# Expert rows read from the end by their count: 17 fills instead of 41, and the sums' weights ordered among the experts

**Profiler page.** One profiled execution on the slowest core, in us unless ns is written; L12 is line 12 of the kernel. 1 busy time (PEld: TensorE's weight loads), 2 busy tenths in 40 slices (PEclk: granted clock), 3 DMA queues, 4 the chain that ended last, 5 costly groups with the idle time before them and its releaser, 6 DMA issues.

```text
span 887.5 us, 13643 instructions
## 1 busy us (share of the span) xinstructions
PE 559.2 (63%) x4004; PEld 433.6 (49%) x4004; DVE 534.1 (60%) x1425; ACT 421.9 (48%) x869; POOL 367.0 (41%) x416
## 2 busy tenths in 40 slices
PE   0275748667878887877410876687878786994000
PEld 0153435445545554554200866677777676884000
DVE  3643637656667567665786755555555555663588
ACT  5043637554656555555200756655655555674000
POOL 7411212644444334334564254455545454566000
PEclk9997979886888778787755899989879988898555
DMA  5998988995655546541224475555566555751786
GB/s 116 251 233 192 261 205 222 261 273 132 141 142 142 129 128 136 143 170 66 75 95 127 153 238 192 188 186 188 186 198 200 192 184 189 223 171 69 290 328 234
DMA packets 68881, 160.88 MB, mean 181 GB/s; under 512 B 12441, under 2 KB 32943, under 8 KB 66784
## 3 DMA queue, kind: packets, MB, share of 16 engines
q1 hardware_dynamic: 47024, 98.75, 38.7%
q0 software_dynamic: 19632, 59.43, 22.4%
q10 hardware_dynamic: 2176, 2.10, 0.7%
HBM read 90.34 MB, written 74.07 MB: 185 GB/s over the span
## 4 chain that ended last, share of the span: by engine, by line
PE 37%; DVE 15%; ACT 12%; issue 10%; DMA 9%; another core or an unknown queue 8%; SPq 6%; POOL 2%; ACTq 0%; DVEq 0%; POOLq 0%
PE SC L1405 9%; PE ST L1253 7%; PE OX L1270 6%; PE ST L1417 5%; DVE OT L1022 3%; DMA ACC<-y_rows 3%; SPq L429 3%; ACT PE_T L1180 3%; DVE MX L731 3%; ACT PE_T L1086 3%; PE SC L1235 3%; DVE PICK L818 3%; PE OX L1417 2%; DMA KP<-k_scr 2%
## 5 line engine op out<-in xcount | busy, mean ns | idle before, releaser
L731 DVE TENSOR_REDUCE MX<-SC 128x4 f32<-128x1024 f32 x128 | 154.6, 1216 | 133.3 <-PE SC L1235 96.1
L1086 ACT ACTIVATE PE_T<-ST 128x512 f32<-128x512 f32 x256 | 140.6, 597 | 184.1 <-PE ST L1253 134.3
L671 POOL DMA_INDIRECT y_rows<-PE_T,IDXE x128 | 127.0, 992 | 164.7 <-ACT PE_T L1180 114.3
L627 POOL DMA_INDIRECT x_rows<-XN,IDX x128 | 125.0, 977 | 75.8 <-DVE IDX L788 41.2
L1253 PE MATMUL ST<-QC,KP 128*128 128x256 f32 x512 | 123.9, 363 | 32.5 <-issue 15.9
L1405 PE MATMUL SC<-XTP,WP 128*128 128x320 f32 x768 | 135.7, 330 | 0.0
L1253 PEld LDWEIGHTS ST<-QC,KP 128*128 128x128 f32 x512 | 87.3, 227 | 82.5 <-issue 38.6
L1405 PEld LDWEIGHTS SC<-XTP,WP 128*128 128x128 f32 x768 | 126.7, 209 | 0.1
L1235 PE MATMUL SC<-KP,QC 32*128 32x256 f32 x512 | 61.9, 350 | 99.1 <-issue 36.8
L1235 PEld LDWEIGHTS SC<-KP,QC 32*128 32x128 f32 x512 | 42.1, 215 | 114.8 <-issue 82.9
L957 DVE TENSOR_TENSOR PE_T<-SC,PE_T 128x320 f32<-128x320 f32 x64 | 31.5, 492 | 110.8 <-ACT PE_T L1162 94.1
(11 more groups left out here) (135 smaller groups left out, 800.2 us busy)
## 6 DMA issues: line engine op xcount, KB each, us to landing
W<-experts_dram SPq DMA_DIRECT2D x64, 384.0 KB
x_rows<-FILL POOLq DMA_DIRECT2D x40, 576.0 KB, 10.4
XE<-x_rows SPq DMA_DIRECT2D x64, 288.0 KB
ACC<-y_rows SPq DMA_DIRECT2D x16, 1024.0 KB, 7.2
QC<-q_scr SPq DMA_DIRECT2D x64, 128.0 KB
X<-x_rows SPq DMA_DIRECT2D x32, 144.0 KB
k_scr<-KS SPq DMA_DIRECT2D x16, 256.0 KB
q_scr<-QS SPq DMA_DIRECT2D x16, 256.0 KB, 5.0
```

The lines of the kernel that those rows point to most:

```text
L627: pool.indirect_dma_start(x_rows, bass.IndirectOffsetOnAxis(ap=IDX[:, rows, k:k + 1], axis=0), XN2[:, rows, :], None).then_inc(dispatched[ ...
L671: pool.indirect_dma_start(y_rows, bass.IndirectOffsetOnAxis(ap=IDXE[:, n % YS, j:j + 1], axis=0), Y[:, n % YS, j, :], None, bounds_check=T ...
L731: nc.vector.tensor_reduce(MX[:, u // 4].rearrange("p r (j g) -> p j r g", j=2)[:, :, :, group(u) % 4], SC[:, u % 2, :, :].rearrange("p j ( ...
L1086: nc.scalar.activation(PE_T[:, h % EXP_RING, :], ST[:, j, :], ACT.Exp, scale=SCALE).then_inc(exp_done, 1)
```

**Timings so far.**

| what | value |
|---|---|
| median of 3 runs | 881.79 us (879.36 to 907.23) |
| profiled execution: its own time | 889.3 us |
| profiled execution: span | 887.5 us, 13643 instructions |
| busy PE, DVE, ACT, POOL (share of the span) | 559.2 us (63%), 534.1 us (60%), 421.9 us (48%), 367.0 us (41%) |
| DMA moved | 160.88 MB, mean 181 GB/s |
| chain that ended last | PE 37%, DVE 15%, ACT 12%, DMA 9%, SP's queue 6% |
| stages, from the timeline | turns 0 to 15 start at 26.6 and end at 408.6 us, drain until 481.5, first expert at 488.05, last y_rows at 822, end 887.5 |

**Computes.**

```python
x = x + jnp.tanh(g_xattn[0]) * _L0_xattn_ref(_layernorm(x, axis=-1), ctx_2048, ctx_2048)
x = x + jnp.tanh(g_ffn[0]) * _L0_ffn_ref(_layernorm(x, axis=-1), ...)
# in _L0_ffn_ref: 64 experts, 8 of them for a token
probs = jax.nn.softmax(logits, axis=-1)
top_v, top_i = jax.lax.top_k(probs, TOP_K)
comb = comb.at[jnp.arange(T)[:, None], top_i].add(top_v)
# for every expert:
y = jax.nn.silu(gate) * up @ w_d.T
acc + c[:, None] * y
```

**Change tried.**

- The dispatch puts an expert's tokens 128 rows further back in its block (`iota` base 1 + P). Only the 128 rows in front of them are filled: 16 DMAs of 576 KB and the dummy block, 17 in place of 41. They are spread over POOL's turns 0 to 11: two a turn in turns 0 to 4, one a turn after that, none ahead of turn 0. Dispatch no longer waits for fills; SP waits for all of them once, ahead of the experts.
- SP reads the count of an expert from TAB into a register and loads the last 128 rows of the block, the 128 ahead of those, and the 64 ahead of those: three DMAs of 144, 144 and 72 KB per expert. Where a count is too small, the reads reach into the filled rows in front. SP's loads of the first eight experts now wait for TAB too.
- The extra passes need no fills of their own any more (not run here).
- `order_weights` for all 16 tiles leaves the turns. 32 instructions (tiles 0 to 3) stand behind `tab`, the other 96 in the loop of experts 8 to 55, two in each step: one between `hidden` and `low_rows`, one between `low_hidden` and `low_weights`. The multiplication of the weights by the gate moves behind the experts.

```diff
+            def load_rows(i, n):
                 e = i * SLOTS + n
-                sp.dma_start(XE[:, n, 0:2, :].rearrange("p j c -> p (j c)"),
-                             x_rows[bass.ds(e * CAP, 2 * P), :].rearrange("(p j) c -> p (j c)", j=2)
-                             ).then_inc(xe_in[n], 16)
-            def load_others(i, n):
...
+                count = sp.value_load(TAB[0:1, bass.ds(e + 2 * NO, 1)], min_val=0, max_val=TOK)
+                def rows(behind, m):
+                    at = e * CAP + (count - behind) * (count > behind) if behind else e * CAP + count
+                    return x_rows[bass.ds(sp.snap(at).with_bounds(min_val=0, max_val=DUMMY - P), m), :]
+                sp.dma_start(XE[:, n, 0, :], rows(0, P)).then_inc(xe_in[n], 16)
+                sp.dma_start(XE[:, n, 1, :], rows(P, P)).then_inc(xe_in[n], 16)
+                sp.dma_start(X3[half(n), n // 2, :], rows(P + ROWS_J[2], ROWS_J[2])).then_inc(x3_in[n // 2], 16)
...
+            sp.wait_ge(filled, 16 * FILLS)
+            sp.wait_ge(tab_dve, TAB_OPS)
             for n in range(SLOTS):
                 load_rows(0, n)
...
             def fills(T, k):
-                if T.b < FILL_TURNS:
-                    first, end = (FIRST_FILLS + (FILLS - FIRST_FILLS) * t // FILL_TURNS for t in (T.b, T.b + 1))
-                    for n in range(first + k, min(first + k + 2, end)):
-                        pool.wait_ge(scored, UNITS * T.b + (n - first) + 1)
-                        fill(n)
+                n = 2 * T.b + k if T.b < TWO_FILLS else T.b + TWO_FILLS
+                if n < FILLS and (k == 0 or T.b < TWO_FILLS):
+                    pool.wait_ge(scored, UNITS * T.b + 4 * k + 1)
+                    fill(n)
...
-                        if T.b in (5, 6):
-                            pool.wait_ge(filled[T.b - 5], 16 * E // 4)
...
-                if T.b == 6:
-                    pool.wait_ge(filled[2], 16 * (E // 8 + 1))
...
-                if T.b in (TILES, TILES + 1, TILES + 2, TILES + 3):
-                    for t in range(3 * (T.b - TILES), 3 * (T.b - TILES) + 3):
-                        order_weights(t)
...
+            def pick(i, n, a):
+                if not isinstance(i, int):
+                    order_weight(i * 2 + (FIRST_PICKS - 2 * SLOTS) // K8 + n // 4, i * (2 * SLOTS) + FIRST_PICKS - 2 * SLOTS + n * 2 + a)
             def expert_step(i, n):
                 hidden(i, n)
+                pick(i, n, 0)
                 if more(i, n + 2):
                     low_rows(i, n + 2)
                 low_hidden(i, n)
+                pick(i, n, 1)
```

More of the change, by code:

```diff
@@ L54 @@
 TAB_N = 2 * NO + E + 1
-FILL_TURNS = 7
 class Turn:
@@ L298, in build @@
         tab_dve = sem("tab_dve")
-        filled = [sem(f"filled{c}") for c in range(3)]
+        filled = sem("filled")
         w_in = [sem(f"w_in{n}") for n in range(SLOTS)]
@@ L318, in build @@
         o_free = sem("o_free")
-        o_fill = sem("o_fill")
         o_loaded = sem("o_loaded")
@@ L342, in hold @@
                 eng.sem_inc(own, 1)
-        FIRST_FILLS = 4
-        FILLS = 2 * E // 4 + E // 8 + 1
+        FILLS = E // 4 + 1
+        TWO_FILLS = 5
         assert SLOTS % YS == 0 and SLOTS % 4 == 0
@@ L508, in _ @@
                     load_rows(i, n)
-                    if n % 2:
-                        load_others(i, n - 1)
             for n in range(YS):
@@ L517, in _ @@
             with sp.If(over > 0):
[L519 to L522, removed]
                 with sp.Fori(0, NO) as i:
@@ L549, in _ @@
             nc.gpsimd.memset(SELC[:, :], 0.0).then_inc(pool_const, 1)
-            nc.gpsimd.iota(IOTI[:, :], pattern=[[CAP, E]], base=1, channel_multiplier=0).then_inc(pool_const, 1)
+            nc.gpsimd.iota(IOTI[:, :], pattern=[[CAP, E]], base=1 + P, channel_multiplier=0).then_inc(pool_const, 1)
             nc.gpsimd.memset(FILL[:, :, :], 0.0).then_inc(pool_const, 1)
@@ L574, in fill @@
             def fill(n):
[L576 to L588, removed]
+                if n < E // 4:
+                    to = bass.AP(x_rows.tensor, 4 * n * CAP * ROW, [[2 * ROW, P // 2], [CAP * ROW, 4], [1, 2 * ROW]])
+                    of = bass.AP(FILL[:, :, :].tensor, 0, [[2 * ROW, P // 2], [0, 4], [1, 2 * ROW]])
+                    return pool.dma_start(to, of).then_inc(filled, 16)
+                return pool.dma_start(x_rows[DUMMY:DUMMY + P, :], FILL[:, 0, :]).then_inc(filled, 16)
             def deviation(T, d, mv, rs, ready, per_tile, done):
@@ L638, in _ @@
             pool.wait_ge(k_zero, 2)
[L639 to L642, removed]
             def turn(T):
@@ L652, in turn @@
                 dispatch(T, 0, 3)
-                fills(T, 2)
+                fills(T, 1)
                 dispatch(T, 3, 8)
                 keep(T)
-                fills(T, 4)
-                if T.b == 6:
-                    pool.wait_ge(filled[2], 16 * (E // 8 + 1))
             turns(turn)
@@ L809, in route_rest, with order_weight @@
                                              BEFORE[:, T.b - 4:T.b - 3], ALU.mult, ALU.add).then_inc(ranked, 1)
[L811 to L819, removed]
+            FIRST_PICKS = 2 * (TILES * K8 // 2 - (E - 2 * SLOTS))
+            def order_weight(t, at):
+                if not (isinstance(at, int) and at == 0):
+                    need(dve, picked, at)
+                nc.vector.scalar_tensor_tensor(
+                    out=PICK[:, :], in0=GOES[:, bass.ds(t, 1), :].rearrange("p a e -> p (a e)"),
+                    scalar=ROWS8[:, bass.ds(at, 1)], in1=PRM[:, bass.ds(t, 1), :].rearrange("p a e -> p (a e)"),
+                    op0=ALU.is_equal, op1=ALU.mult, accum_out=W8[:, bass.ds(at, 1)]).then_inc(picked, 1)
             def x_at(T, d):
@@ L917, in _ @@
             tab(nc.vector.tensor_tensor(A1[:, :], A1[:, :], A2[:, :], ALU.mult))
-            tab(nc.vector.tensor_scalar(RB[:, :], NI[:, :], CNT[:, 2:3], float(P), ALU.subtract, ALU.mult))
-            tab(nc.vector.tensor_scalar(RB[:, :], RB[:, :], EI[:, 1:2], float(MAIN - DUMMY), ALU.add, ALU.add))
+            tab(nc.vector.tensor_tensor(CNT[:, 4:5], CNT[:, 0:1], EI[:, 1:2], ALU.add))
+            tab(nc.vector.tensor_scalar(RB[:, :], NI[:, :], CNT[:, 2:3], float(-P), ALU.subtract, ALU.mult))
+            tab(nc.vector.tensor_scalar(RB[:, :], RB[:, :], CNT[:, 4:5], float(-MAIN - DUMMY), ALU.add, ALU.add))
             tab(nc.vector.tensor_tensor(TB[:, 0:NO], RB[:, :], A1[:, :], ALU.mult))
             tab(nc.vector.tensor_scalar(TB[:, NO:2 * NO], A1[:, :], EI[:, 0:1], None, ALU.mult))
-            tab(nc.vector.tensor_tensor(CNT[:, 4:5], CNT[:, 7:8], EI[:, 1:2], ALU.add))
-            tab(nc.vector.tensor_scalar(TB[:, 2 * NO:2 * NO + E], IDENT[0:E, 0:E], CNT[:, 4:5], None, ALU.mult))
+            tab(nc.vector.tensor_scalar(TB[:, 2 * NO:2 * NO + E], IDENT[0:E, 0:E], CNT[:, 0:1], None, ALU.mult))
             tab(nc.vector.tensor_copy(TB[:, 2 * NO + E:TAB_N], CNT[:, 1:2]))
@@ L930, in _ @@
             over = dve.value_load(TAB[0:1, TAB_N - 1:TAB_N], min_val=0, max_val=NO)
[L931 to L935, removed]
+            for at in range(FIRST_PICKS):
+                if at % K8 == 0:
+                    dve.wait_ge(kept, at // K8 + 1)
+                    dve.wait_ge(route, 8 * (at // K8) + 7)
+                order_weight(at // K8, at)
             def low_rows(i, n):
@@ L968, in indices @@
                 e, s = i * SLOTS + n, n % SLOTS
-                need(dve, xe_in[s], i * 16 + 16)
-                need(dve, x3_in[s // 2], i * 16 + 16)
+                need(dve, xe_in[s], i * 32 + 32)
+                need(dve, x3_in[s // 2], i * 32 + 32)
                 if not (isinstance(i, int) and e < YS):
@@ L994, in _ @@
                 expert_step(0, n)
+            dve.wait_ge(kept, TILES)
+            dve.wait_ge(route, 8 * TILES)
             with dve.Fori(1, E // SLOTS - 1) as i:
@@ L1011, in _ @@
                     nc.vector.tensor_copy(Y[:, 0, 0, :], YP[0]).then_inc(o_weighted, 1)
+            dve.wait_ge(picked, TILES * K8)
+            nc.vector.tensor_scalar(W8[:, :], W8[:, :], TG[:, 1:2], None, ALU.mult).then_inc(gated, 1)
+            dve.wait_ge(gated, 1)
             for t in range(0, TILES, 2):
@@ L1383, in rows_t @@
                 e, s = i * SLOTS + n, n % SLOTS
-                need(pe, xe_in[s], (i + n // SLOTS) * 16 + 16)
+                need(pe, xe_in[s], (i + n // SLOTS) * 32 + 32)
                 if n % 2 == 0:
-                    need(pe, x3_in[s // 2], (i + n // SLOTS) * 16 + 16)
+                    need(pe, x3_in[s // 2], (i + n // SLOTS) * 32 + 32)
                 if not (isinstance(i, int) and e < 1):
```

6 lines of the change are left out of this document (removed).

**Outcome.** Faster: a run takes 3.2% less time than it did.

The changed kernel took **855.72 us** as a median (850.05 to 859.13), the kernel before 885.49 beside it: ratio **0.968**, 95% interval 0.958 to 0.978, so faster by 2.2 to 4.2%. The forecast was 846, a ratio of 0.959 to the median then known; the range 826 to 890. By these medians the gain is 29.8 us, less than the 36 that the forecast took off (881.8 to 846). The profiled executions stand at spans of 887.5 and 848.2: **-39.3 us**, where the sum said -36.2. Disturbed runs are left out of the intervals; where the kernel before scattered too much for one, only medians stand.

What follows compares the result with a forecast made beforehand. Fills filled the DMA engines and held up PE in the early turns; the expert chain ran through PE, ACT and DVE. Attention -41.1, drain -3.1, start +3, picks +5: -36.2, 889.3 to 853.1, scaled to 846 us; range 826 to 890.

Steps and rivals of the forecast that it cites:

- Fills, turns 0 to 5: Fewer fills beside the reads: turn 0 -9.0 us, idle before first scores of turns 2 to 4 -10.3, -3.8, -11.0.
- the 43 us of DMA time: Turns 0 to 3: 17 fewer fills at 2.54 us each free 43 us where DMA was full.
- the floor of 35.8: Turn 1's first scores: PE itself was free at 35.8 us; the forecast took a start at 41.0.
- the 8.7 us from the last read to the scores: Turn 1: scores began 8.7 us after the reads ended; kept as landing time, giving a start at 38.6.
- Turns 6 and 7: POOL's waits for fills vanish; both turns come down to the 23.1 us of turns 8 to 15, together -7.0 us.
- Drain: Turns 16 to 19: 96 picks leave, but POOL's dispatches bound; only gaps waiting for late DVE close, -3.1 us.
- the three last tiles' gaps: Drain: 0.93 us closes entirely, 2.47 falls to 0.30, and 2.03 stays.
- Start of the experts: SP hands over six DMAs and reads two counts before PE's first transposes: +3 us, between 0 and +5.8.
- Picks: Experts' loop, 48 steps with two picks each: +5 us, between 0 and 35.3.
- The rival that they wait for sends: Each pick waits out a whole POOL send, 94 us if none is hidden: 939 us, chance 0.04.
- SP in the loop: SP's added loads and registers cost 0 up to 5.75 us per expert; rival, SP bounds: 871 to 916, chance 0.13.
- Front bound otherwise: Rival: idle times close but turns 1 to 7 take 23.1 us each; about -15 us, 867 us, chance 0.18.

Runs made afterwards that it cites:

- e5: Changed kernel with 41 fills again, four ahead and the rest in turns 0 to 6, without dispatch waiting for them: 883.8 us.
- e4: Changed kernel with all 17 fills in turns 5 to 13, two a turn, none in turns 0 to 4: 816.3 us.
- e3: Changed kernel with the picks back where they were: 24 in each of turns 16 to 19, 32 behind the table: 853.5 us.
- e9: Changed kernel with a 128 x 512 memset on POOL between the third and fourth dispatch send of turns 5 to 15: 818.3 us.
- e10: Changed kernel with a small DMA of 18 KB between the two sends of every expert: 806.8 us.
- e11: Changed kernel with fills two a turn from turn 5, a small DMA between sends in turns 13 to 15, one joined 256-row load per expert: 800.2 us.

**Why the prediction was right, point by point.**

*Fills, turns 0 to 5*: right, and e5 shows it. Turns 0 to 3 took 64.1 us in place of 100.7, and 36.5 us is near the 43 us of DMA time that 17 fills were to free there. The single terms were off both ways. Turn 1 began 4.3 us earlier than forecast, near the floor of 35.8. The first fill is issued at 28.2, behind the key reads, the second at 32.8, behind all, so half of their 5.1 us was counted for nothing. The forecast also kept the 8.7 us from the last read to the scores; they are 4.5 now (32.2 to 36.7), and the scores' last wait is for DVE, not for a read. Turns 1 and 3 gained 8.5 and 8.6, not 10.3 and 11.0, since two fills a turn still meet the reads; e4, without them, gained 4.8 in turns 1 to 4. Turns 2 and 4 gained 2 and 2.5 more.

*Turns 6 and 7*: the size came out right (-6.8 for -7.0), but by luck, since the reason was wrong. I put it down to POOL's waits, and e5 gives 2.3 for them. Turn 6 gained nothing (24.4 before and after). All of the 6.8 is turn 7, whose clock rose from 0.64 to 0.84; its time times its clock is 18.4 us in both the earlier trace rows. What raised the clock is not shown.

*Drain*: mis-sized, -6.6 for -3.1. I counted only the three last tiles' gaps, and these gave 3.6. The sends of tile 12 now start 16.3 after tile 11's, not 18.3, and e3, with the picks back, has 18.4 again (16.2 to 17.6 in the other runs without them). By which wait the picks delayed this one I did not trace.

*Start of the experts*: +1.7 for +3, inside its bounds. Experts 0 to 8 lost another 1.4, which I had at 0. The cause is open: they take 4.5 us each, more than SP's 2.7, and PE waits for a load of rows only once, ahead of the first transposes.

*Picks*: +5.3 for +5, but not shown, as e5's loop says; the agreement may be luck. The rival that they wait for sends is dead: 94 picks in the window from 476 to 733 us had a mean of 279 ns and no idle time, beside 285 before. The Trainium skill (SBUF — State Buffer, Who interferes with whom) lets a DVE instruction with two SBUF inputs wait for a GpSimd instruction that reads SBUF. These picks show no such wait.

*SP in the loop*: 0 was right: from the load of weights to the last load of rows SP takes 2.6 to 4.5 us in the two steps from 568.3 to 576.7, where 5.75 would decide, and no wait of PE in the loop is for a load of rows. This rival failed, though register instructions of 0.72 us are there again. Experts 56 to 63 lost 3.8 us, which I had at 0.

*Front bound otherwise*: this rival took the 23.1 us of turns 8 to 15 for the pace of the work. Turns 1 to 4 ran in 15 to 20, and e9 shows that the 23.1 was not the work's own pace: the same turns go at 20.2 with a 0.54 us pause. The forecast shared the mistake in turns 6 and 7.

Of -39.3, then, the front gave -45.0, turns 8 to 14 -0.7 and the drain -6.6, and what follows took back 13, of which I had forecast 8. The sum is nearer than its terms: the front and the drain gave 8 more than forecast, the rest took 5 more.

**What to carry to other kernels.**

Filling what will be overwritten is paid in DMA time where the DMA engines are full; count it there by bytes, and look for a layout that makes the fill small. A pace that many turns share is not proof that their work sets it: look at what the waits in it are for, above all for signals that come late after their sender's end in the profile, and at the granted clock beside them. Long runs of indirect sends from POOL were worth breaking up here: try one short other instruction between them before anything larger.

**What was not expected of the hardware.**

Eight indirect sends back to back, 0.96 us each and 0.30 apart, went with late signals from PE to DVE and ACT; 0.54 us of memset after the third took 25.0 us of such waits on DVE down to 1.1 in seven turns, and the time of these turns from 162.5 to 141.5. In the experts, where two or three sends of each follow those of the last, a small DMA between them took 36 us off 256, a memset 22 (each one profile). What makes the signals late is not shown: they come from PE's matmuls, which have no part in the sends, and neither the modelled ends nor the lower clock is ruled out as a part of it. Nor is it shown why a DMA does more than a memset in the experts, or why the same loop took 244 us in e5. e10's sends together with e11 were not run.
